# Attention kernel: probs x v in three groups per head instead of four

### What does this kernel compute?

```python
B, C, H, W = (2, 256, 32, 32)   # 8 heads of 32 channels, 1024 positions
def block(x, Wq, Wkv, Wp, ...):
    xn = (x - mean_of_group) / sqrt(var_of_group + 1e-5)
    q, k, v = 1x1 convolutions of xn, plus bias          # 256 -> 3 * 256
    attn = einsum('bhct,bhcs->bhts', q, k) / sqrt(32)
    attn = softmax(attn, axis=-1)
    out = einsum('bhts,bhcs->bhct', attn, v)
    return x + conv1x1(out, Wp) + bp
x = block(block(x, L0 weights), L1 weights)
```

### What was edited?

Probs x v of a head stands after chunks 1, 4 and 7, with two, three and three chunks, in place of after 1, 3, 5 and 7 with two each. The projection and output parts are laid at chunks 0, 2, 3, 5 and 6. Denominators and what follows them (copy, reciprocals, product, high and low part) stand one chunk later. On the DMA queue of SyncE the last step of the far denominators comes before the first load of the next pass's values.

```diff
--- before.py
+++ after.py
@@ -69,30 +69,30 @@
 
 EARLY_AT = {
     0: ((3, 6), (4, 0), (4, 1, 0), (4, 1, 1)),
-    1: ((4, 2), (4, 2), (4, 3, 0), (4, 3, 1)),
-    2: ((4, 4), (4, 6), (4, 7, 0), (4, 7, 1)),
+    1: ((4, 2), (4, 3), (4, 4, 0), (4, 4, 1)),
+    2: ((4, 5), (4, 6), (4, 7, 0), (4, 7, 1)),
     3: ((5, 0), (5, 0), (5, 1, 0), (5, 1, 1)),
-    4: ((5, 2), (5, 4), (5, 5, 0)),
-    5: ((5, 6), (5, 6), (5, 7, 0)),
+    4: ((5, 2), (5, 3), (5, 4, 0)),
+    5: ((5, 5), (5, 6), (5, 7, 0)),
     6: ((6, 0), (6, 2), (6, 3, 0)),
-    7: ((6, 4), (6, 4), (6, 5, 0)),
+    7: ((6, 3), (6, 5), (6, 6, 0)),
     8: ((6, 6), (7, 0), (7, 1, 0), (7, 1, 1)),
-    9: ((7, 2), (7, 4), (7, 5, 0), (7, 5, 1)),
+    9: ((7, 2), (7, 3), (7, 4, 0), (7, 4, 1)),
 }
 LATE_AT = {
     10: ((0, 0), (0, 0), (0, 1, 0), (0, 1, 1)),
-    11: ((0, 2), (0, 4), (0, 5, 0), (0, 5, 1)),
+    11: ((0, 2), (0, 3), (0, 4, 0), (0, 4, 1)),
 }
 OUT_AT = {
-    0: ((1, 0), (1, 2), (1, 3, 0)),
-    1: ((1, 4), (1, 4), (1, 5, 0)),
+    0: ((1, 2), (1, 3), (1, 4, 0)),
+    1: ((1, 5), (1, 5), (1, 6, 0)),
     2: ((1, 6), (1, 6), (1, 7, 0)),
     3: ((2, 0), (2, 0), (2, 1, 0)),
 }
 
 
 
-STATS_AT = {0: (1, 3, 1), 1: (1, 5, 1), 2: (1, 7, 1), 3: (2, 1, 1)}
+STATS_AT = {0: (1, 4, 1), 1: (1, 6, 1), 2: (1, 7, 1), 3: (2, 1, 1)}
 AGGREGATE_AT, MEAN_AT, DEVIATION_AT, SECOND_AT = (2, 2, 0), (2, 3), (2, 4, 0), (2, 4, 0)
 VARIANCE_AT, VAR_AT = (2, 5), (2, 6, 0)
 ROOT_BEFORE = (2, 5)
@@ -104,13 +104,13 @@
 LOW_AFTER = [(3, 1), (3, 2), (3, 3), (3, 4)]
 
 
-AV_AT = {1: (-2, -1), 3: (0, 1), 5: (2, 3), 7: (4, 5)}
+AV_AT = {1: (-2, -1), 4: (0, 1, 2), 7: (3, 4, 5)}
 LEFT = 2
 FIRST_TRANSPOSE_AT = 5
-DEN_AT, TRANSPOSE_AT, EVAC_MAX_AT, INVERT_AT, NORMALIZE_AT = 3, 2, (2, 1), [(4, 0), (5, 0)], (5, 1)
-HIGH_OUT_AT, LOW_OUT_AT = (6, 0), (6, 1)
-DEN_COPY_AT, INVERT_COLUMNS_AT = (4, 0), (5, 1)
-FAR_NORMALIZE_AT, FAR_HIGH_OUT_AT, FAR_LOW_OUT_AT = (1, 1), (2, 0), (2, 1)
+DEN_AT, TRANSPOSE_AT, EVAC_MAX_AT, INVERT_AT, NORMALIZE_AT = 4, 2, (2, 1), [(5, 0), (6, 0)], (6, 1)
+HIGH_OUT_AT, LOW_OUT_AT = (7, 0), (7, 1)
+DEN_COPY_AT, INVERT_COLUMNS_AT = (5, 0), (6, 1)
+FAR_NORMALIZE_AT, FAR_HIGH_OUT_AT, FAR_LOW_OUT_AT = (2, 1), (3, 0), (3, 1)
 DEN_COLS = 1024 // 128
 FIRST_WARM_UP, WARM_UP = 13, 14
 FILLS = {19: 2, 20: 5}
@@ -510,10 +510,10 @@
                         inverse_to_rows(*done)
                     elif done:
                         regroup(*done)
+                    if done and far(*done):
+                        inverse_back(*done)
                     if h == HEADS - 1 and not last:
                         take_values(i, 0)
-                    if done and far(*done):
-                        inverse_back(*done)
                     if last and h == 3:
                         for k in range(4):
 
@@ -964,10 +964,10 @@
                                 if (c, u) == INVERT_COLUMNS_AT:
                                     invert_columns(*done)
                             elif done:
-                                inverts = [(3, 0), (3, 0)] if no_maxima(i, h) else INVERT_AT
+                                inverts = [(4, 0), (4, 0)] if no_maxima(i, h) else INVERT_AT
                                 for a in [a for a, at in enumerate(inverts) if at == (c, u)]:
                                     invert_half(*done, a)
-                                if (c, u) == ((3, 0) if no_maxima(i, h) else NORMALIZE_AT):
+                                if (c, u) == ((4, 0) if no_maxima(i, h) else NORMALIZE_AT):
                                     product(*done)
                                 if (c, u) == LOW_OUT_AT:
                                     head_out_low(*done)
```

### What did one profiled run look like?

One profiled execution on the slowest core, in us unless ns is written; L12 is line 12 of the kernel. 1 busy time (PEld: TensorE's weight loads), 2 busy tenths in 40 slices (PEclk: granted clock), 3 DMA queues, 4 the chain that ended last, 5 costly groups with the idle time before them and its releaser, 6 DMA issues.

```text
span 573.5 us, 11485 instructions
## 1 busy us (share of the span) xinstructions
PE 552.1 (96%) x4182; PEld 344.5 (60%) x4182; DVE 426.9 (74%) x771; ACT 350.8 (61%) x694; POOL 472.8 (82%) x231
## 2 busy tenths in 40 slices
PE   8999998999999999999999899899999999999996
PEld 7865554666665665566766565466666566555554
DVE  5789986676677796677678788667668777776686
ACT  4526668666666557766567555866666555665772
POOL 3608899899999998989999998988999999989600
PEclk8999999999999999999999999999999999999999
DMA  8450133324234323213333422332323432351112
GB/s 302 98 124 18 40 84 85 80 64 91 56 92 114 76 65 84 67 42 81 85 75 110 102 58 58 84 77 67 90 56 95 112 75 66 84 155 31 30 38 93
DMA packets 34487, 47.37 MB, mean 83 GB/s; under 512 B 13248, under 2 KB 25024, under 8 KB 34432
## 3 DMA queue, kind: packets, MB, share of 16 engines
q1 hardware_dynamic: 34336, 46.52, 33.1%
q10 hardware_dynamic: 96, 0.13, 0.1%
HBM read 7.74 MB, written 2.20 MB: 17 GB/s over the span
## 4 chain that ended last, share of the span: by engine, by line
PE 81%; DVE 6%; POOL 5%; ACT 4%; issue 2%; DMA 1%; DVEq 0%; ACTq 0%; POOLq 0%
PE score_q L1077 21%; PE acc L1103 19%; PE score_t L1057 19%; PE misc L1131 11%; POOL psums L604 5%; PE acc L1120 4%; DVE max_part L784 3%; ACT probs L717 2%; PE acc L1131 1%; DVE rden L804 1%; PE score_t L1131 1%; PE acc L1185 1%; PE score_q L1057 1%; ACT v_next L662 1%; DVE qk L912 1%
## 5 line engine op out<-in xcount | busy, mean ns | idle before, releaser
L784 DVE TENSOR_REDUCE max_part<-score_q 128x1 f32<-128x512 f32 x512 | 329.8, 684 | 117.2 <-PE score_q L1077 115.3
L717 ACT ACTIVATE probs<-score_t 128x512 f32<-128x512 f32 x496 | 283.3, 600 | 188.7 <-PE score_t L1057 182.5
L604 POOL TENSOR_TENSOR psums<-psums,probs 128x1024 f32<-128x1024 f32 x154 | 367.0, 2383 | 21.6 <-ACT probs L717 1.6
L1077 PE MATMUL score_q<-k_stack,q_stack 96*128 96x512 f32 x512 | 217.1, 428 | 3.4 <-DVE max_part L784 3.0
L1057 PE MATMUL score_t<-q_stack,k_stack 97*128 97x512 f32 x496 | 203.4, 412 | 6.4 <-ACT probs L717 5.9
L1077 PEld LDWEIGHTS score_q<-k_stack,q_stack 96*128 96x128 f32 x512 | 96.3, 189 | 70.9 <-issue 30.9
L1103 PE MATMUL acc<-probs,v_now 128*32 128x256 f32 x2048 | 137.2, 385 | 0.7 <-DVE head_out L828 0.7
L1057 PEld LDWEIGHTS score_t<-q_stack,k_stack 97*128 97x128 f32 x496 | 94.0, 190 | 47.8 <-ACT probs L717 35.5
L604 POOL TENSOR_TENSOR psums<-probs 128x1024 f32<-128x1024 f32 x30 | 71.5, 2383 | 29.9 <-ACT probs L717 26.7
L1103 PEld LDWEIGHTS acc<-probs,v_now 128*32 128x32 f32 x2048 | 53.8, 109 | 63.9 <-issue 37.3
L623 POOL TENSOR_TENSOR xs<-probs,xs 128x512 f32<-128x512 f32 x1 | 1.3, 1276 | 28.1 <-ACT probs L770 28.1
(11 more groups left out here) (140 smaller groups left out, 428.9 us busy)
## 6 DMA issues: line engine op xcount, KB each, us to landing
q_stack<-qk_hi SPq DMA_DIRECT2D x62, 128.0 KB, 2.4
k_stack<-qk_hi SPq DMA_DIRECT2D x62, 128.0 KB, 2.4
attn<-head_out SPq DMA_DIRECT2D x124, 64.0 KB, 2.1
q_stack<-qk SPq DMA_DIRECT2D x31, 128.0 KB, 2.4
k_stack<-qk SPq DMA_DIRECT2D x31, 128.0 KB, 2.4
rden<-inverse_denominators SPq DMA_DIRECT2D x26, 128.0 KB
v_now<-v_next SPq DMA_DIRECT2D x6, 512.0 KB, 3.2
xs<-in_x SPq DMA_DIRECT2D x4, 512.0 KB, 6.2
```

The costliest lines, as they stand in the source:

```text
L604: nc.gpsimd.tensor_tensor(total, probs[:, 0, :] if a == 1 else total, probs[:, a, :], ALU.add).then_inc(sum_done, 1)
L717: nc.scalar.activation(probs[:, c, HALF * u:HALF * u + HALF], score_bank(i, h, c, u)[:, :], ACT.Exp, scale=SCALE).then_inc(exp_done, 1)
L784: nc.vector.tensor_reduce(max_part[:, h % 2, piece:piece + 1], score_q[(UNITS * h + k) % MAXBANKS][:, :], AX_X, ALU.max, negate=True).then ...
L1077: nc.tensor.matmul(score_q[g % MAXBANKS][:, :], q_stack[0:PARTS, slot, P * c:P * c + P], k_stack[0:PARTS, slot, HALF * u:HALF * u + HALF], ...
```

### How fast was the old version?

| | |
|---|---|
| median of 3 runs | 575.24 us (574.99 to 575.79) |
| profiled execution | 575.38 us, span 573.5 us, granted clock 0.996 |
| TensorE busy | 552.1 us, 96% |
| VectorE busy | 426.9 us, 74% |
| ScalarE busy | 350.8 us, 61% |
| GpSimd busy | 472.8 us, 82% |
| chain that ended last | TensorE 81%, VectorE 6%, GpSimd 5%, ScalarE 4%, issue 2% |
| TensorE probs x v (L1103), busy | 137.2 us |
| TensorE idle before denominators (L1120), for GpSimd | 3.1 us |
| GpSimd additions `psums` (L604), mean of one | 2.383 us |

### What happened to the run time?

Change in run time: +0.44%.

The changed kernel takes 577.78 us (median of six, 577.48 to 579.33) against 575.28 us for the kernel before: slower, with a ratio of 1.0044 and a 95% interval of 1.003 to 1.0058. The profiled execution is the longest of the six (579.33 us, span 577.5 us).

The account below looks back on a forecast made before the run. TensorE was taken to set the pace in most of the span, ScalarE's exponentials in heads with few projection parts. 575.2 - 8.2 + 2.5 - 1.0 = 568.5, rounded up to 569 for GpSimd; range 564.5 to 574.8 us.

Parts of the forecast that it names:

- Step 1: On TensorE, entering and leaving a probs x v group costs 0.34 us; one group fewer in 32 heads, 10.9 us at most.
- Step 2: Two thin heads of eight, paced by ScalarE's exponentials, gain nothing; the other 24 gain 0.34 us each, 8.2 us.
- Step 3: About 2.5 us lost to new waits on two score banks and three maximum banks at ends of three-chunk runs.
- step 5: Closing work in the last pass; the prediction's sum had no term for it.
- Step 4: Later denominators give GpSimd more time, ending the 0.96 us wait at the turn of a pass; about 1 us in all.
- My strongest way to slower: Three-chunk runs outrun VectorE and ScalarE, 64 runs cost 0.2 us or more each, GpSimd's sums bind: 578 us; slower overall 0.13.

### Why was the prediction wrong?

**What was forecast.** 569.0 us, range 564.5 to 574.8, faster with a chance of 0.80. Measured: 577.78 us against 575.28 us before, 2.5 us slower and outside the range. In what follows, a head is named by its place among the eight of a pass.

**The main cause.** The group saving was earned and then spent, because the projection parts in the new places no longer fit between the other engines' work in two heads of eight. Length of heads in the two traces, summed over all passes, changed less before: first heads -5.4 us, fifth and sixth -2.0, third -1.2; against that seventh +4.6 in the first three passes and +1.5 in the last, second +3.3, a stretch at half the clock +1.6, the rest +1.7. Up to rounding that is the 4.0 us between the two profiled executions, and without the clock about the 2.5 between the medians. In the seventh and the second heads TensorE meets, at nine places in all, a projection part that must write the one bank `misc` while the last part is only being read out of it; the next matmul starts 1.1 us after the one before in place of 0.24, some 7.8 us in all, an estimate. For the seventh head an experiment shows it. With the seventh head laid out so that every chunk has work behind it and no part comes before the read-out, it went from 17.95 to 16.79 us and the eighth from 15.38 to 14.99, and the four of ten executions with a mean clock of 0.996 or more took 572.7 to 573.4 us, under the 575.4 of the kernel before beside them. The other six lost the gain to a lower clock, so the median of the ten, 575.87 us, is no faster. Moving parts back to their old places alone, next to three-chunk groups, did not help: the wait for the bank went, but the seventh head took 18.13 us, since two chunks then had nothing behind them. For the second head no layout that keeps both rules was tried. There the bank accounts for 0.9 us a pass in the trace and the empty place behind chunk 0 for some 0.3.

**Step 1, a group costs 0.34 us to enter and leave: right.** The three-chunk group leaves 0.34 us as well. The Trainium skill, "TensorEngine Tiling (Array Packing)", section "Key Properties", says that changing the tiling mode drains TensorE. By that rule the price hangs on the number of changes and not on the chunks in a group, and the trace agrees: 0.34 us with two chunks and with three.

**Step 2, 24 of 32 heads gain it in full and the thin ones, those with few projection parts, nothing: half right.** The fifth and sixth heads gained 0.28 to 0.33 us in the first three passes. The others did not go by the count of their parts: the third heads gained 0.31 to 0.41 there, the fourth to sixth heads of the last pass 0.06 or 0.07, the seventh and second lost. The thin fourth heads of the first three passes, where TensorE's waits for exponentials grew from 1.9 to 2.3 us, did not stay even but lost 0.27 to 0.29 us each, the clock left out.

**Step 3, 2.5 us taken off for new waits at the ends of three-chunk runs: the term that failed.** Second and seventh heads alone lost 9.4 us: 7.9 where the bank turns short and 1.5 in the last pass (step 5). I had priced the runs of chunks and the score banks but not looked up, in the tables of the diff, how long each part has the bank `misc` before the next one wants it; that dependency was in the code. I also took the places of the parts as neutral because their number stayed the same. They are not: a fifth head took 17.63 us with old groups and old places, 17.34 with both new, but 18.77 with new places alone and 18.95 with new groups alone. With new places alone one chunk of that head has nothing behind it on TensorE and the head is 1.1 us longer than before; with new groups alone there are two such chunks and it is 1.6 us longer than with both new. That is several times what a group saves, and the reason read from the traces is that ScalarE needs 1.2 us a chunk for exponentials alone and TensorE 0.94 us for the scores. The whole kernel took 594.1 us with the new places alone and 600.7 us with the new groups and the late closing without them (some 5 us of that by the clock), so each half of the change does harm without the other.

**Step 4, denominators one chunk later end the wait for GpSimd, worth 1.0 us: right in kind, too small.** The waiting went from 3.1 us to 0.0. The first heads of the second and third pass became 1.67 and 1.65 us shorter and that of the last 1.89; after the 0.34 us of the group 1.3 to 1.6 us each remain, of which the wait for GpSimd accounts for 0.95 to 1.23, so 3.1 us in all where I had counted 1. That the later place of the denominators ended it is argued: no run had it without the new groups, and with the new places of the projection parts alone, denominators at their old chunk, the longer heads had no such wait either.

**Step 5, the closing of the last pass: not in the sum.** In the seventh head of the last pass TensorE has few scores to do and reaches the first group of the head's own chunks before VectorE has the low part of the head two back: a wait of 1.59 us, head 10.85 us long in place of 9.40. With the product, high and low parts put back alone the head gained 0.41 us only, as the reciprocals then were what came late (3.57 us of waiting on VectorE), so the late denominators are the likelier source; putting those back was not tried.

**The new order on the DMA queue: not in the sum, and not tried alone.** Behind the first 40 us of the changed kernel no matmul waits more than 0.15 us for a DMA, so it is an unlikely source of the loss.

**The other side of the forecast.** My strongest way to slower gave 578 us, with three-chunk runs outrunning the other engines in every head. The time was near, the mechanism was not: heads whose chunks all had work behind them, the fifth and sixth, did not lose. That the time came near 578 is luck.

### What carries over to other kernels?

When TensorE feeds slower engines through two or three banks, its other work is also their time to catch up: spread it so that something stands behind every chunk, and price a change of order by the gaps that it leaves empty before the switches that it saves. For every shared bank, write down the step at which it is read out and the step at which it is written next; a count of matmuls shows neither. Lay a head out wholly, groups and parts together, since half of such a change can cost far more than the whole: here 19 and 25 us against 2.5.

### What was not expected of the hardware?

A short wait in TensorE's stream may cost twice. In the profiled execution of the changed kernel TensorE waited 0.46 and 0.71 us for exponentials and was busy 1.29 of 2.00 us when the granted clock fell to 0.50, 1.2 GHz. The three-chunk group behind it took 2.79 us in place of 1.50, and the head 1.64 us more. The faster layout of the seventh head had such a fall twice in its profiled execution, behind the same waits of the fourth head in the second and third pass. Its executions fell apart into 572.7 to 573.4 us at a mean clock of 0.996 to 1.000 and 575.8 to 578.0 us at 0.989 to 0.991. The Trainium skill, "TensorE: Matmul & The Clock Gate", section "A second HAM failure mode: psum-queue depth-cycling", tells of a bf16 kernel whose clock goes up and down because TensorE is often briefly idle while it cycles through PSUM banks. Where the clock fell here agrees with that, but such waits do not suffice: the kernel before waited 0.72 us in the same head, was busy 1.28 of 2.00 us and kept its full clock, and so did the changed kernel in two of three passes. What decides between the two stays open.
